# One fused four-stage kernel: the second product of a block one slot later, and the state tile's norm and the mix with it

## The chip, the cores and the metric

The kernel runs on one core of a Trainium2 chip. Five engines work from queues of their own: PE (TensorE, matrix products), DVE (VectorE), ACT (ScalarE), POOL (GpSimd) and SP (SyncE, which issues most DMAs). They wait for one another by semaphores only. The metric is the device time of one execution in microseconds; the median of three runs before the change is 1872.74 us, from 1871.04 to 1874.75.

## The reference

The input x has 16 images of 512 x 512. Four stages are added to it one after the other:

```
x = x + stencil(x)            # zX*lap_x + zY*lap_y + zR*x*(1-x)
x = x + adapter1(x)           # layernorm(x + relu(x Wd + bd) Wu + bu) * g + b, weights picked per image
x = x + adapter2(x)           # the same form, another set of weights
x = x + recurrence(x)         # over the 16 images in order:
    h    = layernorm(gelu(z[l] W1 + b1))          # 512 -> 2048
    phi  = layernorm(h W2 + b2)                   # 2048 -> 512
    s    = (1 - a) * s + a * phi[l]
    every 4th l:  s = layernorm(gelu([s, s two layers back] Wt + bt))     # the mix
```

Each image is one layer l of the recurrence. The first three stages of an image don't depend on the recurrence; only the state s does.

## The kernel before, in words

**Tiles and precision.** A layer has four tiles of 128 tokens (n = 4 l + j), and the 2048 hidden columns are taken in four chunks of 512 (fc). One pair (n, fc) is a block q = 4 n + fc; there are 256. Each product is made from two halves in f16, a high one and a low one, in three terms, so a 512 x 512 product of a tile is 12 matmuls of 128 x 512.

**A block.** The first product of block q (`up_block`, line 1006; matmuls in lines 1019 and 1021) fills hp, one of two PSUM banks. ACT (`hidden`, line 631) takes the gelu in place, copies the high half to hs (f16) and takes the square sum; DVE (`hidden`, line 775) writes the low half, which ends the reading of hp and is counted by lo_done. SP (`turn_hidden`, line 432) transposes hs with a DMA into ht, a ring of four. The second product (`down_block`, line 1023; line 1033) multiplies ht by W2 and adds the four chunks of a tile into phi, one of two PSUM banks. There are two hs buffers, so ACT's copy of block q waits for the transpose of block q-2; the first product of q waits for lo_done of q-2.

**The written order.** Nothing is scheduled at run time. `SLOT` (line 31) is a table from slot number g to events, filled by `place_front`, `place_lap`, `place_tile`, `place_mix`. Every engine walks the slots in the same order (`for g in sorted(SLOT)`) and does what is its part of each event. In slot g PE does the first product of block g, then the events of slot g, then the second product of block g-2. A layer has 16 slots.

**Events of a layer's slots** (numbers within the layer): D, the adapter's down product, in slots 3 and 10 on PE, with relu on ACT and zs on DVE; U, its up product, in slots 4 to 7 and 11 to 14 on PE, with a norm on DVE and a reciprocal root on POOL; T0 to T2, turns (ACT high half and DVE low half into hl, SP transposes) for the next image; LP and L0, the stencil's laps, two rows in slots 7 to 9 and two in slots 14 to 16, on POOL (lines 509) and then DVE; LX, seven loads of the next image on SP, in slot 1; SA, the hidden norm's sums, in slot 4 j + 5.

**Events of a tile's state.** PA (DVE reads phi, statistics, first half of the norm; POOL the root and the factor), PB (DVE adds to s; POOL adds s to the result), ST (SP stores). In a mix layer also T4 (turn of s), XS (ACT copy), MX (the mix product on PE, 25 matmuls), MA (gelu), MN and MB (norm).

Of the kernel before, what the change touches and what calls it, by code (L numbers as in the profile page):

```python
# [23 lines left out]
NTILE = L * NT  # L24
NQ = NTILE * FB
TAIL = 16

SLOT = {g: [] for g in range(-9, NQ + TAIL)}


def is_mix(n):
    return n // NT % EVERY == EVERY - 1
# [69 lines left out]
def place_tile(n):  # L105
    l, j = divmod(n, NT)
    at = lambda c, *events: SLOT[NT * n + c].extend(events)
    if j == 0:
        at(2, ("AB", l))
    at(5, ("SA", n))  # L110
    at(6, ("PA", n))
    at(7, ("PB", n))
    if l % EVERY == 1:
        at((9, 16, 17, 14)[j], ("T", 3, l, j))
    if not is_mix(n):
        at(9, ("ST", n))


def place_mix(n):
    l, j = divmod(n, NT)  # L120
    at = lambda c, *events: SLOT[NT * n + c].extend(events)
    at(8, ("T", 4, l, j), ("XS", n))
    at(10, ("MX", n))
    c = int(n == NTILE - 2)
    at(11 + c, ("MA", n))
    at(12 + c, ("MN", n))
    at(13 + c, ("MB", n))
    at(15 + c, ("ST", n))


# [8 lines left out]
for _n in range(NTILE):  # L139
    place_tile(_n)  # L140
for _n in filter(is_mix, range(NTILE)):
    place_mix(_n)
# [44 lines left out]
def build(nc, x, zx, zy, zr, id1, id2, alpha, dn_w1, dn_b1, up_w1, up_b1, ln_g1, ln_b1,  # L187
# [6 lines left out]
    with ExitStack() as ctx:  # L194
# [111 lines left out]
        def wait(eng, s_, value):  # L306

            if value > 0:
                eng.wait_ge(s_, value)
# [197 lines left out]
        def _(pool):  # L507
# [9 lines left out]
            def event(e):  # L517
# [5 lines left out]
                if e[0] == "XG":  # L523
                    _, y_, m, j = e
                    pool.wait_ge(vec_ld, (2 * m + y_ + 1) * 32)
                    if y_ == 0:
                        pool.wait_ge(l0x, m * NT + j + 1)
                        free_xr(m, j)
                    else:
                        pool.wait_ge(tlo_done, TURN[1, m, j] + 1)  # L530
                    tt(xr[:, m % 2, j], turn_src(y_, m, j), vec_of(2 * m + y_)[:, 1], ALU.add, xg_done)
                if e[0] == "U":
                    _, y_, m, j = e
                    i = UP[y_, m, j]
                    pool.wait_ge(mvf_done, i + 1)
                    wait(pool, xn_done, i)
                    rstd(rs, mv[:, 1:2], eps, i * 2, rsf_done)
# [89 lines left out]
        def _(act):  # L627
# [20 lines left out]
            def event(e):  # L648
# [44 lines left out]
                if e[0] == "D":  # L693
                    _, y_, m, j = e
                    w, i, cols = 2 * m + y_, DOWN[e[1:]], tile_cols(j)
                    z = fp[:, BANK[e], 0:cols.stop - cols.start]
                    act.wait_ge(dn_done, i + 1)
                    act.wait_ge(ubr_ld, (w + 1) * 48)
                    act.activation(z, z, ACT.Relu, bias=dnb[:, w % 2:w % 2 + 1], scale=1.0 / WS).then_inc(relu_done, 1)
                    act.wait_ge(relu_done, i + 1)  # L700
                    if w == 1:
                        act.wait_ge(up_done, UP[0, 0, j] + 1)
                    elif w > 1:
                        act.wait_ge(up_done, ups_of(w - 1))
                    copy(zs[:, 0, cols], z, zhi_done)
# [276 lines left out]
        def _(pe):  # L982
# [23 lines left out]
            def up_block(q):  # L1006

                n, fc = divmod(q, FB)
                l, j = divmod(n, NT)
                if fc == 0:  # L1010
                    wait_turn(pe, 2, l, j)
                if q == 0:
                    pe.wait_ge(s_w1l, NT)
                    pe.wait_ge(s_b1, 1)
                wait(pe, lo_done, q - 1)
                cols, h = slice(fc * D, (fc + 1) * D), hp[:, q % 2]
                for k in range(NT):
                    for u, v in ((0, 0), (0, 1), (1, 0)):
                        pe.matmul(h, x3t[:, u, k, j * P:(j + 1) * P], w1s[:, v, k, cols],  # L1019
                                  start=(k == 0 and u == 0 and v == 0), stop=False)  # L1020
                pe.matmul(h, ones[:, 0], b1r[:, cols], start=False, stop=True).then_inc(w1_done, 1)  # L1021

            def down_block(q):

                n, fc = divmod(q, FB)
                pe.wait_ge(ht_ld[q % 4], 16 * (q // 4 + 1))
                if fc == 0:
                    wait(pe, y2_done, n - 1)
                if q < FB:
                    pe.wait_ge(s_wsl, fc + 1)  # L1030
                for k in range(NT):
                    for t, (u, v) in enumerate(((0, 0), (0, 1), (1, 0))):
                        last = pe.matmul(phi[:, n % 2], ht[:, q % 4, u, k], w2s[:, v, NT * fc + k],  # L1033
                                         start=(fc == 0 and k == 0 and t == 0),
                                         stop=(fc == FB - 1 and k == NT - 1 and t == 2))
                last.then_inc(w2_done, 1)
# [58 lines left out]
            for g in sorted(SLOT):  # L1095
                if 0 <= g < NQ:
                    up_block(g)
                for e in SLOT[g]:
                    event(e)
                if 2 <= g < NQ + 2:  # L1100
                    down_block(g - 2)


_INS = ['x', 'condB_zX', 'condB_zY', 'condB_zR', 'itok_B_0_6', 'itok_B_0_8', 'condB_alphaparams',
# [21 lines left out]
```

## Time and profile before

| | us |
|---|---|
| median of three runs | 1872.74 |
| the profiled execution | 1874.01 |
| its span, first instruction to last | 1872.0 |
| PE busy | 1716.3 |
| DVE busy | 1358.9 |
| POOL busy | 835.1 |
| ACT busy | 788.8 |

The profile is of one execution, with times in microseconds from the start of its span. An engine's idle time is counted in front of the instruction that had to wait, with the releaser that ended it. An engine with much idle time is no cost by itself; idle time of PE, which is busy for most of the span, is the candidate. PE's matmuls are pipelined: 12 of 512 columns that follow each other start 0.2165 us apart at the full clock.

### The profile page before, as it was taken

Reading aid. Unit: us, or ns where it says so; the run is one execution under the profiler, and the core shown is the slowest. Engines: PE = TensorE matmul, PEld = TensorE weight load, DVE = VectorE, ACT = ScalarE, POOL = GpSimd, SP = SyncE. Lnnn points to the kernel's source line nnn. Section 1 sums busy time; section 2 is a strip of 40 time slices with the busy share of each in tenths; the row PEclk is TensorE's granted clock in tenths of the full one; section 3 lists DMA queues with packets and bytes.
Section 4 is the critical chain, followed back from the end, with each engine's and each line's share of the span. In section 5 each row is a group of like instructions: output and inputs, shape, how many; then the busy total and the mean of one; then the engine's idle time right before and its main releaser. Section 6 shows DMA issues by size and latency. Waiting matters only on the chain.

```text
span 1872.0 us, 25553 instructions
## 1 busy us (share of the span) xinstructions
PE 1716.3 (92%) x7805; PEld 759.7 (41%) x7805; DVE 1358.9 (73%) x2036; ACT 788.8 (42%) x1780; POOL 835.1 (45%) x1068
## 2 busy tenths in 40 slices
PE   1658879999999999999999999999999999999997
PEld 0223334443444444444444444444444444444443
DVE  4787668788676877868676786868678686867433
ACT  2354434444434344444344434445444444444332
POOL 2274345444444644445444454545444453543212
PEclk9879989999999999999999999999999999999999
DMA  8335655655546465565646455565645556555422
GB/s 282 85 64 129 140 124 111 138 113 111 123 89 137 106 129 108 106 132 113 141 97 139 86 103 129 113 147 119 134 92 99 119 110 141 108 108 101 85 55 52
DMA packets 563988, 216.22 MB, mean 116 GB/s; under 512 B 516328, under 2 KB 532744, under 8 KB 561162
## 3 DMA queue, kind: packets, MB, share of 16 engines
q1 hardware_dynamic: 560732, 207.23, 52.3%
q10 hardware_dynamic: 3120, 7.37, 1.1%
q8 instruction: 62, 1.02, 0.2%
q14 instruction: 74, 0.61, 0.1%
HBM read 71.91 MB, written 16.78 MB: 47 GB/s over the span
## 4 chain that ended last, share of the span: by engine, by line
PE 37%; DVE 25%; issue 13%; POOL 13%; DMA 7%; ACT 4%; SPq 1%; DVEq 0%; POOLq 0%; ACTq 0%
PE hp L1019 14%; PE phi L1033 13%; POOL tiny L509 5%; DMA late<-late 5%; DVE late L769 5%; PE fp L1090 4%; DVE tiny L804 4%; DVE y L769 3%; DVE xr L769 3%; POOL lh L509 3%; DVE hl L769 2%; PE fp L1000 2%; POOL x L509 2%; POOL la L509 2%; ACT hl L629 2%
## 5 line engine op out<-in xcount | busy, mean ns | idle before, releaser
L1033 PE MATMUL phi<-w2s,late 128*128 128x512 f16 x3072 | 713.5, 382 | 38.3 <-DMA late<-late 37.8
L1019 PE MATMUL hp<-w1s,x3t 128*128 128x512 f16 x3072 | 709.9, 381 | 24.2 <-DVE late L769 22.3
L509 POOL TENSOR_TENSOR tiny<-tiny 128x1 f32<-128x1 f32 x544 | 272.6, 501 | 879.5 <-DVE tiny L773 626.1
L1033 PEld LDWEIGHTS phi<-w2s,late 128*128 128x128 f16 x3072 | 299.3, 99 | 417.6 <-DMA late<-late 58.8
L1019 PEld LDWEIGHTS hp<-w1s,x3t 128*128 128x128 f16 x3072 | 298.8, 98 | 398.3 <-DVE late L769 35.0
L637 ACT ACTIVATE hp<-hp 128x512 f32<-128x512 f32 x256 | 148.9, 582 | 423.4 <-PE hp L1021 422.8
L629 ACT ACTIVATE hl<-xr 128x512 f16<-128x512 f32 x128 | 80.5, 629 | 360.2 <-DVE xr L769 360.2
L769 DVE SCALAR_TENSOR_TENSOR late<-hp,late 128x512 f16<-128x512 f32 x256 | 174.5, 682 | 69.3 <-ACT late L643 69.1
L769 DVE SCALAR_TENSOR_TENSOR xr<-y,tiny,xr 128x512 f32<-128x512 f32 x128 | 172.3, 1346 | 71.1 <-POOL tiny L509 71.1
L629 ACT ACTIVATE late<-hp 128x512 f16<-128x512 f32 x256 | 153.0, 598 | 57.4 <-DMA late<-late 50.2
L643 ACT ACTIVATE late<-hp 128x512 f16<-128x512 f32 x256 | 151.4, 591 | 0.0
L769 DVE SCALAR_TENSOR_TENSOR y<-fp,xr 128x512 f32<-128x512 f32 x128 | 87.7, 685 | 63.1 <-PE fp L1072 62.8
L769 DVE SCALAR_TENSOR_TENSOR la<-x,coef,la 128x512 f32<-128x512 f32 x64 | 65.7, 1027 | 79.1 <-POOL la L509 79.0
L769 DVE SCALAR_TENSOR_TENSOR hl<-xr,hl 128x512 f16<-128x512 f32 x128 | 106.2, 830 | 16.2 <-ACT hl L629 8.8
L1000 PE MATMUL fp<-ft,ws 128*128 128x512 f16 (+1 forms) x396 | 84.0, 363 | 35.8 <-DMA ft<-hl 35.8
L509 POOL TENSOR_TENSOR xr<-x,vec 128x512 f32<-128x512 f32 x64 | 97.3, 1522 | 40.0 <-DMA vec<-in_L_cond_ln_b 22.6
L509 POOL TENSOR_TENSOR lh<-xin 128x510 f32<-128x510 f32 x120 | 114.6, 973 | 0.0
L509 POOL TENSOR_TENSOR xr<-xr,late 128x512 f32<-128x512 f32 x52 | 67.9, 1306 | 103.2 <-DVE late L769 85.7
L1072 PE MATMUL fp<-ws,zs 128*128 128x512 f16 x372 | 103.2, 387 | 0.0
L769 DVE SCALAR_TENSOR_TENSOR y<-y,tiny,vec 128x512 f32<-128x512 f32 x124 | 96.8, 780 | 4.4
L1021 PE MATMUL hp<-b1r,ones 128*128 128x512 f16 x256 | 97.0, 379 | 0.0
L769 DVE SCALAR_TENSOR_TENSOR zs<-fp,zs 128x512 f16<-128x512 f32 (+1 forms) x38 | 22.8, 600 | 98.9 <-ACT zs L629 98.9
(122 smaller groups left out, 1709.2 us busy)
## 6 DMA issues: line engine op xcount, KB each, us to landing
xin<-in_x SPq DMA_DIRECT2D x16, 1024.0 KB
out<-xr SPq DMA_DIRECT2D x48, 256.0 KB, 3.0
wraw<-in_L_cond_W SPq DMA_DIRECT2D x32, 256.0 KB, 2.8
xin<-in_x SPq DMA_DIRECT2D x32, 252.0 KB
wraw<-in_L_cond_down_w SPq DMA_DIRECT2D x16, 256.0 KB, 2.7
wraw<-in_L_cond_up_w SPq DMA_DIRECT2D x16, 256.0 KB, 3.4
vec<-in_L_cond_ln_g SPq DMA_DIRECT2D x16, 256.0 KB, 3.9
vec<-in_L_cond_ln_b SPq DMA_DIRECT2D x16, 256.0 KB, 4.7
```

Source lines behind the costliest of these rows:

```text
L509: pool.tensor_tensor(out_, a, b, op).then_inc(done, 1)
L629: act.activation(out_, in_, ACT.Copy, scale=scale).then_inc(done, 1)
L637: act.activation(h, h, ACT.Gelu, scale=1.0 / WS, accum_out=hst[:, n % 2, 0, fc:fc + 1])\
L643: act.activation(hs[:, b, 1], h, ACT.Square, accum_out=hst[:, n % 2, 1, fc:fc + 1]).then_inc(sq_done, 1)
L769: dve.scalar_tensor_tensor(out_, a, sc, b, op0, op1).then_inc(done, 1)
L804: dve.bn_stats(bn, y[:, :]).then_inc(bnf_done, 1)
L1000: last = pe.matmul(out_, lhs(u, a), rhs(v, b), start=(q == 0 and t == 0), stop=(q == n - 1 and t == 2))
L1019: pe.matmul(h, x3t[:, u, k, j * P:(j + 1) * P], w1s[:, v, k, cols], start=(k == 0 and u == 0 and v == 0), stop=False)
L1021: pe.matmul(h, ones[:, 0], b1r[:, cols], start=False, stop=True).then_inc(w1_done, 1)
L1033: last = pe.matmul(phi[:, n % 2], ht[:, q % 4, u, k], w2s[:, v, NT * fc + k], start=(fc == 0 and k == 0 and t == 0), stop=(fc == FB - 1 an ...
L1072: last = pe.matmul(bank, zs[:, u, j * P:(j + 1) * P], ws_of(w)[:, v, 1], start=False, stop=(u == 1))
L1090: last = pe.matmul(fp[:, 3], left, wts[:, v, NT * h + k], start=False, stop=(h == 0 and k == NT - 1 and t == 2))
```

## The change

A constant LAG of 3 takes the place of the 2 in PE's loop, so the second product of block q stands in slot q+3 (before: q+2). The events that need its result move by one slot: PA from 6 to 7, PB from 7 to 8 and, in mix layers, T4, XS, MX, MA, MN, MB by one each. The store ST, the sums SA and the turn T3 stay. No buffer, wait or operation is added or removed.

```diff
--- before.py
+++ after.py
@@ -24,6 +24,8 @@
 NTILE = L * NT
 NQ = NTILE * FB
 TAIL = 16
+
+LAG = 3
 
 
 
@@ -108,8 +110,8 @@
     if j == 0:
         at(2, ("AB", l))
     at(5, ("SA", n))
-    at(6, ("PA", n))
-    at(7, ("PB", n))
+    at(7, ("PA", n))
+    at(8, ("PB", n))
     if l % EVERY == 1:
         at((9, 16, 17, 14)[j], ("T", 3, l, j))
     if not is_mix(n):
@@ -119,12 +121,12 @@
 def place_mix(n):
     l, j = divmod(n, NT)
     at = lambda c, *events: SLOT[NT * n + c].extend(events)
-    at(8, ("T", 4, l, j), ("XS", n))
-    at(10, ("MX", n))
+    at(9, ("T", 4, l, j), ("XS", n))
+    at(11, ("MX", n))
     c = int(n == NTILE - 2)
-    at(11 + c, ("MA", n))
-    at(12 + c, ("MN", n))
-    at(13 + c, ("MB", n))
+    at(12 + c, ("MA", n))
+    at(13 + c, ("MN", n))
+    at(14 + c, ("MB", n))
     at(15 + c, ("ST", n))
 
 
@@ -1097,8 +1099,8 @@
                     up_block(g)
                 for e in SLOT[g]:
                     event(e)
-                if 2 <= g < NQ + 2:
-                    down_block(g - 2)
+                if LAG <= g < NQ + LAG:
+                    down_block(g - LAG)
 
 
 _INS = ['x', 'condB_zX', 'condB_zY', 'condB_zR', 'itok_B_0_6', 'itok_B_0_8', 'condB_alphaparams',
```

What moves on PE is seen by the wait of the second product. The place is slots 2 and 3 of a layer (the boundary shown in the rows below as 689 to 705 us has the same order): hp is the first product, fp<-ft,ws the adapter's down product, phi the second product, with ht_ld the landing that it waits for. Before:

```order
L1019 MATMUL hp<-w1s,x3t 128x512 [waits lo_done]
L1019 MATMUL hp<-w1s,x3t 128x512 x11
L1021 MATMUL hp<-b1r,ones 128x512
L1033 MATMUL phi<-w2s,late 128x512 [waits y2_done,ht_ld0]
L1033 MATMUL phi<-w2s,late 128x512 x11
L1019 MATMUL hp<-w1s,x3t 128x512 [waits lo_done]
L1019 MATMUL hp<-w1s,x3t 128x512 x11
L1021 MATMUL hp<-b1r,ones 128x512
L1000 MATMUL fp<-ft,ws 128x512 [waits xt_ld1,xt_ld0,wc_lo,yf_done]
L1000 MATMUL fp<-ft,ws 128x512 x11
L1033 MATMUL phi<-w2s,late 128x512 [waits ht_ld1]
```

After:

```order
L1021 MATMUL hp<-w1s,x3t 128x512 [waits lo_done]
L1021 MATMUL hp<-w1s,x3t 128x512 x11
L1023 MATMUL hp<-b1r,ones 128x512
L1035 MATMUL phi<-w2s,late 128x512 [waits ht_ld3]
L1035 MATMUL phi<-w2s,late 128x512 x11
L1021 MATMUL hp<-w1s,x3t 128x512 [waits lo_done]
L1021 MATMUL hp<-w1s,x3t 128x512 x11
L1023 MATMUL hp<-b1r,ones 128x512
L1002 MATMUL fp<-ft,ws 128x512 [waits xt_ld1,xt_ld0,wc_lo,yf_done]
L1002 MATMUL fp<-ft,ws 128x512 x11
L1035 MATMUL phi<-w2s,late 128x512 [waits y2_done,ht_ld0]
```

In slot 2 the second product waited for the landing in ring place 0 (the block whose first product was two slots back) and now for place 3, the block before that; the one for place 0 stands in slot 3, behind the next first product and the adapter's down product.

On POOL the place is slots 13 to 0 of an ordinary layer. tiny<-tiny are the reciprocal roots (two operations each) and tiny<-tiny,coef the factor at the end of PA; x, lh and la are one lap row; xr<-xr,late is PB's addition. Before:

```order
L509 TENSOR_TENSOR tiny<-tiny 128x1 x6
L509 TENSOR_TENSOR tiny<-tiny,coef 128x1
L509 TENSOR_TENSOR tiny<-tiny 128x1 x2
L509 TENSOR_TENSOR x<-xin 128x512
L509 TENSOR_TENSOR lh<-xin 128x510
L509 TENSOR_TENSOR lh<-xin 128x2
L509 TENSOR_TENSOR la<-la,xin 128x512
L509 TENSOR_TENSOR xr<-xr,late 128x512
L509 TENSOR_TENSOR x<-xin 128x512
```

After:

```order
L511 TENSOR_TENSOR tiny<-tiny 128x1 x6
L511 TENSOR_TENSOR x<-xin 128x512
L511 TENSOR_TENSOR lh<-xin 128x510
L511 TENSOR_TENSOR lh<-xin 128x2
L511 TENSOR_TENSOR la<-la,xin 128x512
L511 TENSOR_TENSOR tiny<-tiny 128x1 x2
L511 TENSOR_TENSOR tiny<-tiny,coef 128x1
L511 TENSOR_TENSOR x<-xin 128x512
L511 TENSOR_TENSOR lh<-xin 128x510
L511 TENSOR_TENSOR lh<-xin 128x2
L511 TENSOR_TENSOR la<-la,xin 128x512
L511 TENSOR_TENSOR xr<-xr,late 128x512
```

Before, PA's root and factor stood in slot 14 ahead of both lap rows, and PB's addition between them. Afterwards PA's three operations stand between the two lap rows, and PB's addition behind the second.

On DVE the place is slots 14 to 0. late<-hp is the low half of a block, la and x are a lap row, late<-phi to late<-late,tiny,rows is PA, late<-late,tiny is PB, hl are turns. Before, from the low half of slot 14's block:

```order
L769 SCALAR_TENSOR_TENSOR late<-hp,late 128x512
L769 SCALAR_TENSOR_TENSOR la<-x,coef,la 128x512
L769 SCALAR_TENSOR_TENSOR x<-lh,coef,la 128x512
L769 SCALAR_TENSOR_TENSOR late<-late,tiny 128x512
L769 SCALAR_TENSOR_TENSOR late<-hp,late 128x512
L769 SCALAR_TENSOR_TENSOR hl<-xr,hl 128x512
L769 SCALAR_TENSOR_TENSOR hl<-x,hl 128x512
L769 SCALAR_TENSOR_TENSOR la<-x,coef,la 128x512
L769 SCALAR_TENSOR_TENSOR x<-lh,coef,la 128x512
L769 SCALAR_TENSOR_TENSOR late<-hp,late 128x512
```

After:

```order
L771 SCALAR_TENSOR_TENSOR x<-lh,coef,la 128x512
L771 SCALAR_TENSOR_TENSOR late<-phi,tiny,rows 128x512
L901 BN_STATS tiny<-late 128x6
L775 BN_AGGR tiny<-tiny 128x2
L771 SCALAR_TENSOR_TENSOR late<-late,tiny,rows 128x512
L771 SCALAR_TENSOR_TENSOR late<-hp,late 128x512
L771 SCALAR_TENSOR_TENSOR hl<-xr,hl 128x512
L771 SCALAR_TENSOR_TENSOR hl<-x,hl 128x512
L771 SCALAR_TENSOR_TENSOR la<-x,coef,la 128x512
L771 SCALAR_TENSOR_TENSOR x<-lh,coef,la 128x512
L771 SCALAR_TENSOR_TENSOR late<-late,tiny 128x512
L771 SCALAR_TENSOR_TENSOR late<-hp,late 128x512
```

PB stood between lap row 2 and the next low half. Now PA stands there, and PB stands between lap row 3 and the low half behind it.

## Rows read from the trace of the kernel before

**Rows 1.** The page: busy time, share of the span, instructions of each engine.

```profile
PE 1716.3 (92%) x7805; PEld 759.7 (41%) x7805; DVE 1358.9 (73%) x2036; ACT 788.8 (42%) x1780; POOL 835.1 (45%) x1068
```

**Rows 2.** Waits of PE: engine, line, releaser: us in total, times, longest.

```profile
PE fp L1070 <- DVE zs L769: 41.6, 8, 13.2
PE phi L1033 <- DMA late<-late: 37.8, 30, 3.5
PE fp L1000 <- DMA ft<-hl: 35.8, 1, 35.8
PE hp L1019 <- DVE late L769: 22.3, 22, 5.8
```

**Rows 3.** The same view from 245 us to the end.

```profile
PE phi L1033 <- DMA late<-late: 33.8, 28, 3.5
PE hp L1019 <- DVE late L769: 18.5, 19, 5.8
```

**Rows 4.** Timeline of PE, slots 2 and 3: start us, us, engine line op, idle before.

```profile
689.35 2.76 PE L1019 MATMUL hp<-w1s,x3t 128*128 128x512 f16 x12 [0.65 <-DVE late L769]
691.95 0.38 PE L1021 MATMUL hp<-b1r,ones 128*128 128x512 f16 x1
693.84 2.76 PE L1033 MATMUL phi<-w2s,late 128*128 128x512 f16 x12 [1.51 <-DMA late<-late]
696.44 2.75 PE L1019 MATMUL hp<-w1s,x3t 128*128 128x512 f16 x12
...
702.79 2.76 PE L1033 MATMUL phi<-w2s,late 128*128 128x512 f16 x12 [0.79 <-DMA late<-late]
```

**Rows 5.** Timeline of SP in the same stretch.

```profile
693.02 2.72 SPq L369 DMA_DIRECT2D xin<-in_x  x7
...
696.26 1.49 SPq L436 DMA_TRANSPOSE late<-late  x1
```

**Rows 6.** Timeline of ACT in the same stretch.

```profile
703.11 0.60 ACT L629 ACTIVATE late<-hp 128x512 f16<-128x512 f32 x1 [2.97 <-DMA late<-late]
```

**Rows 7.** Busy time by stretch: us, PE, PEld, DVE, ACT, POOL, PEclk, DMA, GB/s.

```profile
468.00:472.00 4.00, 4.00 (x12) 1.45 (x11) 3.83 (x5) 2.13 (x5) 2.47 (x4) 0.57 0.97 342
```

**Rows 8.** Timeline of DVE, slots 14 to 1 of the next boundary.

```profile
772.33 0.75 DVE L769 SCALAR_TENSOR_TENSOR late<-phi,tiny,rows 128x512 f32<-128x512 f32 x1
...
774.82 0.68 DVE L769 SCALAR_TENSOR_TENSOR y<-fp,xr 128x512 f32<-128x512 f32 x1
...
781.83 0.75 DVE L769 SCALAR_TENSOR_TENSOR la<-x,coef,la 128x512 f32<-128x512 f32 x1 [1.71 <-POOL la L509]
...
783.29 0.74 DVE L769 SCALAR_TENSOR_TENSOR late<-late,tiny 128x512 f32<-128x512 f32 x1
783.95 0.68 DVE L769 SCALAR_TENSOR_TENSOR late<-hp,late 128x512 f16<-128x512 f32 x1
...
785.85 1.75 DVE L769 SCALAR_TENSOR_TENSOR hl<-x,hl 128x512 f16<-128x512 f32 x1
789.90 0.75 DVE L769 SCALAR_TENSOR_TENSOR la<-x,coef,la 128x512 f32<-128x512 f32 x1 [2.30 <-POOL la L509]
...
791.36 0.68 DVE L769 SCALAR_TENSOR_TENSOR late<-hp,late 128x512 f16<-128x512 f32 x1
792.14 0.69 DVE L769 SCALAR_TENSOR_TENSOR hl<-x,hl 128x512 f16<-128x512 f32 x1
```

**Rows 9.** Timeline of POOL in the same stretch.

```profile
774.17 1.14 POOL L509 TENSOR_TENSOR tiny<-tiny 128x1 f32<-128x1 f32 x2 [3.81 <-DVE tiny L773]
775.39 0.19 POOL L509 TENSOR_TENSOR tiny<-tiny,coef 128x1 f32<-128x1 f32 x1
...
784.11 1.27 POOL L509 TENSOR_TENSOR xr<-xr,late 128x512 f32<-128x512 f32 x1 [2.32 <-DVE late L769]
```

**Rows 10.** Timeline of PE, slot 2 behind a mix layer.

```profile
578.82 2.76 PE L1019 MATMUL hp<-w1s,x3t 128*128 128x512 f16 x12 [1.88 <-DVE late L769]
```

**Rows 11.** Timeline of DVE, slot 4, the pass that makes zs.

```profile
705.50 0.69 DVE L769 SCALAR_TENSOR_TENSOR zs<-fp,zs 128x512 f16<-128x512 f32 x1 [6.59 <-ACT zs L629]
```


## The prediction

> Words used here: a slot is one step of the written order; 16 slots make a layer. The first product of a slot fills hp (line 1019, bias 1021), the second adds into phi (line 1033) from the transposed hidden block; "lo" is DVE's pass that ends the reading of hp, "ht" the landed transpose. "Slot 2" is the third slot of a layer.
>
> **What bounds the kernel now.** I read the engine shares first: PE is busy for 92% of the span, DVE 73%, POOL 45% [rows 1]. So the time is PE's work plus PE's idle time, and the next view is who PE waits for. Over the whole span four waits matter [rows 2]: 41.6 us in eight waits for zs and 35.8 us in one wait for ft, 37.8 us in 30 waits of the second product for a transpose, 22.3 us in 22 waits of the first product for lo. Asked again from 245 us on, the first two are gone (they belong to the start), and 33.8 us in 28 waits for ht and 18.5 us in 19 waits for lo remain [rows 3]. The change is aimed at the 33.8 us. The third view is PE's timeline at one place where they occur, slots 2 to 4 of a layer [rows 4]: at 693.84 and 702.79 the second product waits 1.51 and 0.79 us. The row understates the loss: after the bias matmul at 691.95 the next matmul normally starts 0.21 us later, and it came 1.89 later, so 1.68 us were lost, 0.17 more than the idle time says.
>
> Why ht is late there: SP issues seven loads of the next image from 693.02 for 2.72 us, and only then, at 696.26, the transpose of the slot before [rows 5]; it is the one that PE's wait at 702.79 ends with. ACT waits for the same landing until 703.11 [rows 6], because the two hidden buffers make slot 3's copy wait for the transpose of slot 1.
>
> **The change, part by part.** No instruction is added or removed. What moves, and what follows from it:
>
> 1. The second product is one slot later. It then has a whole slot more for the transpose: at least one first product (12 matmuls and the bias) and one second product, 2.81 + 2.60 = 5.41 us, from the starts 689.35 to 691.95 plus 0.21, and 693.84 to 696.44 [rows 4]. The longest of the waits is 3.5 us [rows 3], so all 28 go, unless PE runs ahead by more than it now does. Gain: 33.8 + 28 x 0.17 = 38.6 us. The ring of four transposed tiles adds no wait: the transpose of block q needs the second product of q-4, which now stands in slot q-1, ahead of the first product q that the same transpose needs anyway.
>
> 2. Clock. Behind one of the long waits PE's granted clock is 0.57 of full between 468 and 472 us [rows 7], so mostly the 1.2 GHz level of its two: 12 matmuls start in 4 us where 4/0.2165 = 18.5 would, 6.5 x 0.2165 = 1.4 us lost. I count three such tails after 245 us: 4.2 us gained.
>
> 3. What is lost at once. In the start PE waits for zs as before (13.2 us the longest [rows 2]), since other engines set it; behind the last such wait one second product more is left to do: minus 2.60 us. Some of the 28 waits lie in slots 14 to 0, in a stretch whose length the other engines set (next part), and come back there: minus 2, an estimate from their being the small ones. At the end of the program three second products instead of two follow the last first product; PE works through them without a pause, and the chain behind the last one is what it was: nothing.
>
> 4. The norm of the state tile (PA: four DVE passes and three tiny POOL operations; PB: one pass and a POOL addition) and the mix are one slot later. PA moves from slots 2, 6, 10, 14 to 3, 7, 11, 15; PB from 3, 7, 11, 15 to 4, 8, 12, 0. Their work lies beside PE's; what counts is who stands behind them. That is the boundary of two layers. Now, in slot 14 PA takes DVE from 772.33 to 774.82, then the adapter tile's passes follow, POOL makes lap row 2, DVE waits 1.71 us for it (781.83), does PB (783.29), POOL adds (784.11), POOL makes lap row 3, DVE waits 2.30 us for that (789.90), and directly behind it, at 791.36, comes the lo for which the first product of slot 2 waits [rows 8, 9]. ACT is in the same queue. After the change POOL's lap row 3 stands behind PA's tiny operations instead of behind PB's addition, and PB stands between the lap and lo. Between the two laps: PA up to its statistics, 772.33 to 774.17 = 1.84 us, and POOL's three operations, 774.17 to 775.58 = 1.41 us, instead of PB with the addition, 783.29 to 785.38 = 2.09 us: 1.2 us more. PB behind the lap: 783.29 to the next row's 783.95, 0.7 us more. Against this, slot 14 begins its adapter passes without PA, up to 2.49 us earlier; but PA and PB now stand in slots 11 and 12, ahead of the adapter tiles of 11 to 13, and eat most of it; I take 0.6. So lo comes 1.9 - 0.6 = 1.3 us later, between -0.6 and 1.9, and PE waits there already (0.65 us at 689.35 [rows 4]). Eleven of the fourteen boundaries are of this kind: 14 us lost, bounds 7 us gained and 21 lost. Three follow a mix layer. There a third turn (T4) stands beside two others in slot 0, and PE waits 1.88 us for lo (578.82 [rows 10]); that turn moves to the slot behind, and PE has a mix product more in the stretch. I take half of 3 x 2 us back: plus 3, bounds 0 and 6.
>
> 5. A wait that can take the place of the old one: the adapter product of slot 4 needs zs. PE would reach it from 689.35 [rows 4] after three first, two second and one down product (12 matmuls too): 3 x 2.81 + 3 x 2.60 = 16.2, at 705.6. zs ends at 705.50 + 0.69 = 706.2 [rows 11], because ACT, held until 703.11 by the landing of ht, does the relu behind it. So 0.6 us come back here, and less by what lo's delay at slot 2 already took. I take 3 us for all layers, bounds 0 and 12.
>
> Sum: 38.6 + 4.2 - 2.6 - 2 - 14 + 3 - 3 = 24 us. The profiled execution took 1874.0 us (span 1872.0 and 2.0 around it), 1.3 above the median of the three runs, inside their range. 1874.0 - 24 = 1850, and 1849 against the median.
>
> A rule to weigh. DVE's pass hl<-x takes 1.75 us at 785.85, while POOL runs the lap, and 0.69 at 792.14, while POOL is idle [rows 8]. By the Trainium skill (GPSIMD Engine Reference, section 8, Key points) POOL shares its SBUF interfaces with VectorE, and DVE instructions with two SBUF inputs contend; hl<-x is one, and the rows agree. PB is one too. In slots 8 and 0 POOL waits for PB and can't disturb it; in slots 4 and 12 POOL may be at its shift addition then. Its result of its own is the second rival.
>
> **The rivals.**
> - Full gain. The boundary is covered (the 2.49 us of slot 14 come through), the slot 4 wait stays away, the mix boundaries give 6: 38.6 + 4.2 - 2.6 - 2 + 6 = 44, so 1830. For it: the waits for lo are short, 0.65 us. Against: DVE already idles there for POOL twice.
> - Contended PB. If PB takes 1.75 instead of 0.74 us in slot 12, it delays the adapter tiles of 12 to 14 and the whole boundary by 1.0 us more: 11 x 1.0 = 11 us, so 1860 (the 1.75 us is that of hl<-x [rows 8]; the rule beside it is the one above). For it: that pass. Against: POOL's shift can be done before PB comes.
> - The wait only moves. ACT's copy still waits for the transpose two slots back [rows 6], and what PE no longer waits for at phi it waits for at zs and lo: half of the 24 us, 1861; if all of it, or if transposes are later than the 5.41 us of new room, no change, 1873. Against the latter: 3.5 is the longest.
> - Slower. POOL and DVE hand the lap rows to and fro. In slot 8 lap row 1 follows row 0 on POOL directly now; afterwards PB's addition stands between them, and it waits for PB, which waits behind DVE's two passes on row 0: 781.83 to 783.29, PB to 784.11, addition 1.27, together 3.5 us more before row 1 [rows 8, 9]; at the boundary 1.9. If all 5.4 us reached PE in 14 layers, that would be 76 us. It decides from (38.6 + 4.2 - 2.6 - 2) / 14 = 2.7 us a layer; with 3.5 a layer, 49 - 38 = 11 slower: 1885. For it: DVE's idle time for the lap (1.71 and 2.30 us) shows no reserve on POOL's side. Against: the lo of slot 9, behind row 1, is needed only in slot 11, two slots and a down product later.
>
> **The numbers.** Forecast 1849, chance 0.47, its own range 1838 to 1862; full gain 0.14; contended PB 0.11; moved in part 0.10, wholly or no effect 0.07; slower 0.11. The time 1849 us is that of the forecast. The range 1831 to 1872 leaves out the lower half of the full gain and the slower case. A difference of 0.2% (3.7 us) is about what can be told from none: faster means below 1869.0. Faster: 0.47 + 0.14 + 0.11, and 0.08 of the wait moved in part, 0.80; within 0.2%: the other 0.02 and 0.07, 0.09; slower: 0.11.
>
> **What the changed profile would show.** Step 1 is right if the waits of the second product for its transpose fall from 37.8 us to below 8, with 0 to 3 us at the first and last blocks. Step 2: no stretch below full clock after 300 us. Step 4: waits of the first product for lo grow from 22.3 to about 30 to 38 us, at slot 2 of ordinary layers, with DVE's order lap, PA, lo at slot 15 and POOL's row 3 behind the tiny operations; above 60 us the slower rival decides, and slot 11 would show it. Step 5: the adapter's waits for zs show a few rows of under 2 us after 245 us. The forecast fails if the waits for ht stay above 20 us, or if lo's grow by as much as ht's fall.

## The result and the profile after

The changed kernel took 1844.24 us (median of four runs, 1843.44 to 1844.96), the kernel before 1872.74 (median of three runs; a fourth of 6435.83 us is left out): a ratio of 0.9848, 95% interval 0.9836 to 0.9859. The forecast was 1849, range 1831 to 1872. The profiled execution of after took 1844.96 us, its span is 1842.4, 29.6 less than before. Code lines below are two higher than before (1019 is 1021, 1033 is 1035).

The page's busy times answer [rows 1]; the same work is done, in less time:

```profile
PE 1706.4 (93%) x7805; PEld 761.4 (41%) x7805; DVE 1343.8 (73%) x2036; ACT 792.3 (43%) x1780; POOL 823.9 (45%) x1068
```

Waits of PE over the whole span (engine, line, releaser: us, times, longest), against [rows 2]:

```profile
PE fp L1072 <- DVE zs L771: 50.6, 17, 13.2
PE fp L1002 <- DMA ft<-hl: 35.5, 1, 35.5
PE hp L1021 <- DVE late L771: 32.6, 23, 7.6
```

and from 245 us to the end, against [rows 3]:

```profile
PE hp L1021 <- DVE late L771: 21.4, 18, 7.6
PE fp L1072 <- DVE zs L771: 9.8, 9, 3.5
PE fp L1085 <- DVE late L771: 2.6, 1, 2.6
```

No row of the second product waiting for its transpose is left (33.8 us before). New is the adapter's wait for zs, 9.8 us; the wait for lo grew by 2.9.

PE's timeline from slot 2 to slot 4 (start, us, instruction, idle before), against [rows 4]:

```profile
681.88 2.76 PE L1021 MATMUL hp<-w1s,x3t 128*128 128x512 f16 x12 [0.96 <-DVE late L771]
684.48 0.38 PE L1023 MATMUL hp<-b1r,ones 128*128 128x512 f16 x1
684.69 2.75 PE L1035 MATMUL phi<-w2s,late 128*128 128x512 f16 x12
687.28 2.75 PE L1021 MATMUL hp<-w1s,x3t 128*128 128x512 f16 x12
...
692.68 2.75 PE L1035 MATMUL phi<-w2s,late 128*128 128x512 f16 x12
...
699.13 0.39 PE L1072 MATMUL fp<-ubs,ones 128*128 128x512 f16 x1 [0.89 <-DVE zs L771]
```

The second products at 684.69 and 692.68 start at once. In slot 4 PE is stopped by zs. SP and ACT show why, against [rows 5, 6]; first SP, then ACT:

```profile
686.06 2.66 SPq L371 DMA_DIRECT2D xin<-in_x  x7
...
689.24 1.46 SPq L438 DMA_TRANSPOSE late<-late  x1
```

```profile
695.99 0.60 ACT L631 ACTIVATE late<-hp 128x512 f16<-128x512 f32 x1 [5.01 <-DMA late<-late]
...
697.05 0.66 ACT L701 ACTIVATE fp<-fp,tiny 128x512 f32<-128x512 f32 x1
697.75 0.60 ACT L631 ACTIVATE zs<-fp 128x512 f16<-128x512 f32 x1
```

The transpose behind the seven loads of the next image still lands late: it is issued at 689.24, and ACT goes on at 695.99. PE no longer needs it at once, but ACT's copy does, and the relu and zs stand behind that copy.

The boundary of two layers on DVE, against [rows 8]:

```profile
769.91 0.75 DVE L771 SCALAR_TENSOR_TENSOR la<-x,coef,la 128x512 f32<-128x512 f32 x1 [1.70 <-POOL la L511]
...
771.37 0.74 DVE L771 SCALAR_TENSOR_TENSOR late<-phi,tiny,rows 128x512 f32<-128x512 f32 x1
...
775.08 1.75 DVE L771 SCALAR_TENSOR_TENSOR hl<-x,hl 128x512 f16<-128x512 f32 x1
779.14 0.75 DVE L771 SCALAR_TENSOR_TENSOR la<-x,coef,la 128x512 f32<-128x512 f32 x1 [2.31 <-POOL la L511]
...
780.60 0.75 DVE L771 SCALAR_TENSOR_TENSOR late<-late,tiny 128x512 f32<-128x512 f32 x1
781.26 0.68 DVE L771 SCALAR_TENSOR_TENSOR late<-hp,late 128x512 f16<-128x512 f32 x1
```

and on POOL, against [rows 9]:

```profile
773.21 1.14 POOL L511 TENSOR_TENSOR tiny<-tiny 128x1 f32<-128x1 f32 x2 [3.33 <-DVE tiny L775]
774.43 0.19 POOL L511 TENSOR_TENSOR tiny<-tiny,coef 128x1 f32<-128x1 f32 x1
774.57 1.72 POOL L511 TENSOR_TENSOR x<-xin 128x512 f32<-128x512 f32 x1
```

From lap row 2 to lap row 3 on DVE it is 9.23 us (769.91 to 779.14), before 8.07; from row 3 to lo 2.12 (to 781.26), before 1.46. The stretch whose clock was 0.57 before [rows 7] runs at full clock (us, busy time of PE, PEld, DVE, ACT, POOL with instructions, clock, DMA share, GB/s):

```profile
468.00:472.00 4.00, 4.00 (x20) 1.83 (x19) 3.47 (x6) 1.61 (x4) 1.01 (x2) 1.00 1.00 271
```

Where the 29.6 us came from: PE's last wait of the start, for lo in slot 1 of the second image's layer, ends at 245.56 us before and at 245.22 after. From there on the starts of PE's matmuls are compared. What a step is longer than 0.2165 us is its gap; a gap over 0.3 us counts as a wait. Eight and more gaps of about 0.2 us in a row are a stretch at half clock (the 1.2 GHz level): there the granted clock reads 0.52 to 0.66, and at the single gaps of 0.1 to 0.3 us 1.00.

| gap on PE | before | after | change | forecast |
|---|---|---|---|---|
| second product, for ht | 38.4 | 0 | -38.4 | -38.6, 2 of it back |
| stretches at half clock | 6.9 | 4.3 | -2.6 | -4.2 |
| single gaps of 0.1 to 0.3 us | 3.3 | 0.6 | -2.8 | 0 |
| first product, for lo, ordinary layers | 9.1 | 16.5 | +7.4 | +14 |
| first product, for lo, slot 2 behind a mix | 6.5 | 0 | -6.5 | -3 |
| adapter, slot 4, for zs | 0 | 11.2 | +11.2 | +3 |
| left behind the start: one second product | | | +2.6 | +2.6 |
| end of the last wait of the start | 245.6 | 245.2 | -0.3 | 0 |

These sum to -29.4 us, and smaller gaps give the other 0.2. The last wait of the start itself is longer after (7.8 us for 6.0), but only because PE comes to it earlier. Of the 17 single gaps before, ten stand at matmuls of the second product.

### The profile page after: what moved, and what is told of

Its sections match the earlier page's. It is cut to its first block, busy times and chain, and to the rows that moved or that the text cites. A ratio compares the mean times of both kernels' runs of the same rounds, so it can differ in the third digit from the quotient of the medians.

```text
span 1842.4 us, 25553 instructions
## 1 busy us (share of the span) xinstructions
PE 1706.4 (93%) x7805; PEld 761.4 (41%) x7805; DVE 1343.8 (73%) x2036; ACT 792.3 (43%) x1780; POOL 823.9 (45%) x1068
## 4 chain that ended last, share of the span: by engine, by line
PE 41%; DVE 21%; POOL 12%; issue 11%; DMA 7%; SPq 4%; ACT 3%; DVEq 0%; POOLq 0%; ACTq 0%
PE phi L1035 16%; PE hp L1021 15%; DMA late<-late 5%; DVE late L771 4%; POOL tiny L511 4%; PE fp L1092 4%; DVE tiny L806 3%; POOL lh L511 3%; DVE y L771 3%; DVE xr L771 2%; POOL x L511 2%; DVE hl L771 2%; PE fp L1002 2%; POOL la L511 2%; PE fp L1074 2%
## 5 line engine op out<-in xcount | busy, mean ns | idle before, releaser
L1021 PE MATMUL hp<-w1s,x3t 128*128 128x512 f16 x3072 | 713.5, 382 | 34.1 <-DVE late L771 32.6
L1035 PE MATMUL phi<-w2s,late 128*128 128x512 f16 x3072 | 705.7, 380 | 0.0
L511 POOL TENSOR_TENSOR tiny<-tiny 128x1 f32<-128x1 f32 x544 | 263.9, 485 | 739.3 <-DVE tiny L775 511.4
L631 ACT ACTIVATE late<-hp 128x512 f16<-128x512 f32 x256 | 153.0, 598 | 85.3 <-DMA late<-late 78.1
L771 DVE SCALAR_TENSOR_TENSOR la<-x,coef,la 128x512 f32<-128x512 f32 x64 | 56.0, 875 | 106.2 <-POOL la L511 106.1
L511 POOL TENSOR_TENSOR lh<-xin 128x510 f32<-128x510 f32 x120 | 110.8, 942 | 0.0
L771 DVE SCALAR_TENSOR_TENSOR hl<-xr,hl 128x512 f16<-128x512 f32 x128 | 97.1, 758 | 15.7 <-ACT hl L631 8.3
L511 POOL TENSOR_TENSOR xr<-x,vec 128x512 f32<-128x512 f32 x64 | 88.2, 1379 | 45.0 <-DMA vec<-in_L_cond_ln_b 26.7
L806 DVE BATCH_NORM_STATS2 tiny<-y 128x6 f32<-128x512 f32 x128 | 88.9, 695 | 4.4
```

Of the source, the lines that this page charges most:

```text
L511: pool.tensor_tensor(out_, a, b, op).then_inc(done, 1)
L631: act.activation(out_, in_, ACT.Copy, scale=scale).then_inc(done, 1)
L771: dve.scalar_tensor_tensor(out_, a, sc, b, op0, op1).then_inc(done, 1)
L806: dve.bn_stats(bn, y[:, :]).then_inc(bnf_done, 1)
```

## Experiments

Labels name runs; each time stands against the kernel before of the same session (medians 1871.8 to 1875.2), with a 95% interval of the ratio. "Waits" are PE's from 245 us on.

**The two halves of the change.** Only the lag (the rest of the order as before):

```diff
-                if 2 <= g < NQ + 2:
-                    down_block(g - 2)
+                if 3 <= g < NQ + 3:
+                    down_block(g - 3)
```

> Only PE's part of the change: the second product three slots behind, while the norm of the state tile (PA, PB) and the mix stay in their old slots. PA then stands on DVE in the same slot in which PE makes the last second product it reads. Theory A (the room in front of the transpose is the gain, and the events had to follow because DVE would wait for PE): PE's wait for the transposes is 0 to 3 us in all, but DVE waits for phi at most of the 64 PA, some 1 to 4 us each (1.8 us in total before), lo is late behind it, PE's waits for lo and zs grow above 60 us, and the time is 1885 to 1960. Rival B (PE's order is all that counts, DVE has reserve): DVE's wait stays beside other work and the time is that of the full change, 1840 to 1850.

Measured: 1958.12 us, 1.0445 [1.0428, 1.0462]. The waits of DVE (whole span) show the mechanism:

```profile
DVE late L769 <- PE phi L1033: 93.4, 20, 10.8
```

Before, this row is 1.8 us. DVE takes up PA in slot 2, but PE makes the last product that PA reads only at the end of that slot. Everything behind PA on DVE stands meanwhile, lo among it: PE's waits for lo are 88.7 us in 66 rows, and for zs 17.8 in 22. DVE's waits are fewer and longer than expected, 20 of up to 10.8 us. The events have to move with the lag.

Only the events (after, with the lag put back to 2):

```diff
-LAG = 3
+LAG = 2
```

> Only the events' part: PA, PB and the mix one slot later, the second product two slots behind as before. Theory A: the waits for transposes stay near 38 us; the three waits of 2 us behind mix layers go (minus 6), the boundaries of ordinary layers cost about 8 us in waits for lo, as in the full change; time 1868 to 1882. Rival B (the moved DVE and POOL work is what brings lo and the transposes in time): the waits for transposes fall below 20 us and the time to 1840 to 1858.

Measured: 1862.97 us, 0.9946 [0.9928, 0.9963]; waits for ht 31.4 us in 23 rows, for lo 18.5 in 16. Faster than I had expected: the moved norm and mix don't cost by themselves. The span is 11.0 us shorter than before; by the starts 3.5 of that are stretches at half clock (3.4 for 6.9), 3.2 single gaps and 3.2 waits for ht, while the waits for lo are level. With the lag on top the span falls from 1861.0 to 1842.4.

Only the fourth turn of a mix layer (T4 with its copy XS, slot 8 to slot 9):

```diff
-    at(8, ("T", 4, l, j), ("XS", n))
+    at(9, ("T", 4, l, j), ("XS", n))
```

> The kernel before with only the mix turn T4 and its copy XS one slot later (slot 9 instead of 8, so slot 1 of the next layer instead of slot 0 for the third tile); all else as before. Theory: three turns in slot 0 share two hl buffers, the third waits for a transpose to land and holds ACT's gelu and DVE's lo; without it the three waits of PE of about 2 us behind mix layers go: 1866 to 1870, and the waits for lo fall by 5 to 6.5 us. Rival: those waits went in the full change because PA and MN left slots 14 and 16, so T4 alone changes less than 2 us: 1871 to 1874.

Measured: 1870.44 us, 0.9979 [0.9966, 0.9992]; waits for lo 11.6 us, 6.9 less than before, and 2.8 us new, of the mix product for its own turn. By the starts no wait for lo is left in slot 2 behind a mix layer, so T4 in slot 0 was the whole of the 6.5 us that PE lost there. The time fell by 4.2 us only, 0.4 short of the theory's range, since the mix product's waits take part of it back.

The kernel after once more, as a control beside the next runs:

> The changed kernel once more, unaltered, as the measure for the three beside it: 1842 to 1847.

Measured: 1844.62 us, 0.9841 [0.982, 0.9862].

**The loads of the next image**, moved from slot 1 to slot 3, in the kernel before and in after:

```diff
-    at((-2 - b, 5)[m - 1] if m < 3 else 1, ("LX", m))
+    at((-2 - b, 5)[m - 1] if m < 3 else 3, ("LX", m))
```

> The kernel before with only the next image's seven loads issued in slot 3 instead of slot 1 (for all layers from the third image on). Theory (the transposes of slots 0 and 1 are late because SP issues the loads ahead of them and the loads take the DMA engines): PE's waits for transposes fall from 37.8 us to 10 to 22 us, time 1848 to 1862. Rival (they are late because lo is late, the loads only happen to be there): waits for transposes stay above 30 us, time 1868 to 1876. Third possibility: the loads in slot 3 delay the transposes of slots 2 and 3 as much, and the waits only move to slots 4 and 5.

In before: 1865.64 us, 0.9956 [0.9939, 0.9972]; waits for ht 26.6 us in 21 rows. By the starts, those of slot 3 are all gone (9.4 us before), those of slot 2 stayed (24.1 us, before 23.3). The time lies between the ranges of theory and rival. So the cause I had given for late transposes, the seven loads, is the cause in slot 3 only.

> The changed kernel with the next image's seven loads issued in slot 3 instead of slot 1. Theory (step 5 of the prediction: in slot 3 ACT's copy is held by the late transpose of slot 1, relu and zs stand behind it, and PE waits for zs in slot 4): ACT's wait for transposes falls from 78 us to below 40 us, PE's waits for zs after 245 us fall from 9.8 us to below 3.5, time 1833 to 1838. Rival (zs is late for another reason, the adapter's down product or ACT's own queue): waits for zs stay above 7 us, time 1842 to 1847.

In after: 1832.78 us, 0.9782 [0.9765, 0.98]. No wait for zs is left, and ACT's waits for ht fall from 78.1 us to:

```profile
ACT late L631 <- DMA late<-late: 19.8, 20, 2.6
```

That is the new wait of after named by what causes it: loads, then transpose, then ACT's copy, then zs.

**The order of the lap on POOL.** In slots 8 and 15 the lap row is made ahead of the state's work, in after, without and with the moved loads:

```diff
+                kinds_of = [("XG",), ("T",), ("SA", "PA", "PB", "MN", "MB"), ("U",), ("LP", "CP")]
+                if g > 0 and g % 16 in (8, 15):
+                    kinds_of.insert(2, kinds_of.pop())
```

> The changed kernel with one change of POOL's order: in slots 8 and 15 of a layer the lap row comes ahead of PB's addition (slot 8) and of PA's root and factor (slot 15), so POOL makes two lap rows without waiting for DVE between them. Theory (step 4: the wait for lo in slots 1 and 2 of ordinary layers is the hand-over of lap rows between POOL and DVE): PE's waits for lo after 245 us fall from 21.4 us to 8 to 14 (the one of 7.6 us at the start stays), time 1832 to 1840. Rival (DVE passes beside POOL's lap take longer, as hl<-x does with 1.75 instead of 0.69 us, and PA's root comes later): lo is as late as before, time 1842 to 1850.

Lap alone: 1857.80 us, 0.9924 [0.9899, 0.995]: 13 us slower than after, against the forecast. The waits:

```profile
PE fp L1075 <- DVE zs L774: 23.1, 10, 3.5
PE hp L1024 <- DVE late L774: 12.3, 10, 7.9
PE fp L1005 <- DVE ws L774: 3.5, 7, 0.5
```

The wait for lo fell as expected, and PE, now earlier at slot 4, waits there for zs instead, 23.1 us for 9.8. zs hangs on the landing of a transpose behind the loads, and PE coming earlier doesn't move that. The profiled execution's span is 9.8 us longer than that of after. By the starts 9.0 of this are three rows: 10.1 less for lo, 13.5 more for zs, and 5.6 of new waits of the down product D, mostly for ws. Why zs came later by more than PE gained is not shown.

> Both edits in the changed kernel: loads in slot 3 and the lap rows first. If the two waits are independent the gains add up: 1823 to 1834. If one wait only hides the other (the wait for zs in slot 4 counts from lo in slot 2), the time is that of the better one, 1832 to 1838.

Both: 1824.07 us, 0.9741 [0.972, 0.9761], the fastest version run. Waits for zs are none, for lo 8.5 us, of which 7.9 are the first one. By the starts the waits for lo in slot 2 fall from 14.5 us in e6 to none, so they come from POOL's order, as step 4 of the prediction has it. Between e6 and this version the lap's order gains 6 to 9 us with the loads out of the way, and loses 13 with them in it.

> The run e8 again, beside the two runs of this call, so that they stand against it on the same chip: 1822 to 1829 us.

Again, beside the next two: 1826.50 us, 0.9762 [0.9743, 0.9781].

**Is the third slot of lag needed?** That version with `LAG = 2` (the "gradient loads" in what was expected are the seven image loads):

> The kernel after with the gradient loads of a layer in slot 3 and the rows of the lap made ahead (as in the run e8), but with the second product two slots behind the first again. Theory A: slot 2's wait for the transposed tile does not come from the loads; its up can only start when slot 0's is finished, and the tile then lands later than one first product. It comes back with the shorter lag: PE's waits for ht after 245 us sum to 20 to 30 us (some 11 rows of 2.5), and the time is 1840 to 1856 against some 1824 with three slots. Theory B: the loads and the lap had been the whole cause of late tiles, so that the third slot of lag buys nothing once they are moved: waits for ht under 8 us and 1822 to 1832.

Measured: 1872.96 us, 1.0007 [0.9995, 1.0019], slower than either theory said: all of the gain was gone. From 245 us:

```profile
PE phi L1038 <- DMA late<-late: 35.6, 23, 4.0
PE hp L1024 <- DVE late L774: 6.6, 7, 5.1
```

Of that, 33.0 us by the starts are in slot 2 of the eleven ordinary layers, 3.0 each. In e2, slot 2 has 13.0 us of waits for lo and 21.9 for ht; here none for lo and 33.0 for ht. One end, set elsewhere, stood behind both. SP shows it, around one such place:

```profile
682.57 1.29 SPq L431 DMA_TRANSPOSE ft<-hl  x1
685.21 0.36 SPq L391 DMA_DIRECT2D vec<-in_L_cond_ln_g  x1
685.67 0.38 SPq L391 DMA_DIRECT2D vec<-in_L_cond_ln_b  x1
686.85 0.31 SPq L400 DMA_DIRECT2D ubr<-in_L_cond_up_b  x1
687.25 0.25 SPq L400 DMA_DIRECT2D ubr<-in_L_cond_ln_b  x1
687.68 0.36 SPq L401 DMA_DIRECT2D tiny<-in_L_cond_down_b  x1
688.14 1.25 SPq L438 DMA_TRANSPOSE late<-late  x1
```

DVE's low half of slot 0's block, and PE's second product that needs it:

```profile
683.09 0.68 DVE L774 SCALAR_TENSOR_TENSOR late<-hp,late 128x512 f16<-128x512 f32 x1
```

```profile
691.44 2.76 PE L1038 MATMUL phi<-w2s,late 128*128 128x512 f16 x12 [2.75 <-DMA late<-late]
```

The block is ready at 683.77, and its transpose is issued at 688.14: five small loads stand in front of it on SP. Their addresses are picked at run time; the five DMA issues are 1.66 us of the 4.18 between 683.86 and 688.04, and the rest lies in the gaps ahead of them, where SP loads the index into registers (0.85 and 0.27 us). Behind some of these waits PE also runs at the 1.2 GHz level for a while, as here behind one of 3.07 us that ends at 1122.61 (columns as above):

```profile
1123.00:1127.00 4.00, 4.00 (x13) 1.51 (x11) 2.90 (x6) 2.03 (x5) 0.00 (x0) 0.57 1.02 221
```

There are five such stretches after 300 us, one in e2; the length of the wait alone doesn't decide it, as one of 2.79 us (by the starts, at 1330.5) has such a stretch behind it and one of 2.91 (at 691.4) has none.

So the same kernel, lag 2, with these small loads moved too (LU, LV):

```diff
-    at(2 * (m == 1), ("LV", 2 * m))
-    at(0, ("LU", 2 * m))
+    at(2, ("LV", 2 * m))
+    at(0 if m == 1 else -2, ("LU", 2 * m))
```

> The run e9 (second product two slots behind, gradient loads in slot 3, lap rows made ahead) with one thing more: the small per-image loads that SP issues in slot 0 are moved, the bias rows (ubr and the down bias) to slot 14 of the layer before, the two norm vectors (vec) to slot 2. Theory A: slot 2's wait for the transpose comes from SP's order. In e9 the low half of slot 0's block ends at 683.77 us, but SP issues its transpose only at 688.14, behind these loads, which hold SP from 683.86 on. Without them in front the transpose is issued some 4 us earlier and lands before PE wants it at 688.7: the waits for ht after 245 us fall from 35.6 to under 12 us and the time from 1873 to 1830 to 1845. Theory B: the wait is the bare way from low half to landed transpose, or ACT's queue, and the loads only fill SP's idle time: waits for ht stay at 28 to 36 us and the time at 1862 to 1876.

Measured: 1828.79 us, 0.9769 [0.9752, 0.9787]. The waits from 245 us:

```profile
PE hp L1024 <- DVE late L774: 6.9, 9, 5.0
PE phi L1038 <- DMA late<-late: 4.2, 11, 1.4
PE fp L1005 <- DVE ws L774: 3.5, 7, 0.5
```

and DVE's low half, then SP at the same place of the layer:

```profile
672.13 0.68 DVE L774 SCALAR_TENSOR_TENSOR late<-hp,late 128x512 f16<-128x512 f32 x1
```

```profile
671.62 1.29 SPq L431 DMA_TRANSPOSE ft<-hl  x1
673.00 2.07 SPq L438 DMA_TRANSPOSE late<-late  x1
```

The low half ends at 672.81 and the transpose follows at 673.00. The waits for ht fell as theory A said, the time a little further. One edit to SP's order takes away 44 us; in the profiled executions it is 42.3, of which by the starts 33.3 are waits for ht and 8.2 stretches at half clock. With it, lag 2 stands at 0.9769 and lag 3 (without it) at 0.9741 and 0.9762; the intervals overlap. In this version the third slot is a cover for SP's order; where that order is put right, it has little or no use for it. Lag 3 and these loads moved together were not run, nor was the kernel before with only these loads moved.

**A wait of D for ws.** The small weight copy CW one slot earlier, in the fastest version:

```diff
-    at(1, ("CW", 2 * m))
+    at(0 if m > 1 else 1, ("CW", 2 * m))
```

> As the run e8, with the small weight copy of the second and later blocks made in slot 0 of its layer's turn instead of slot 1. Theory A: the waits of D for ws that stand in e8 (3.5 us in 7 rows after 245 us) end because the copy comes a slot too late; they go, and the time is 1819 to 1823. Theory B: the copy now stands ahead of the ups of slots 0 and 1 and holds up the first product behind it: waits for lo rise by 3 us or more above e8's 8.5, and the time is 1824 to 1830.

Measured: 1825.10 us, 0.9749 [0.973, 0.9768], no difference, and the row for ws is as before, 3.5 us in 7. By the starts, those seven waits are in slot 10, whose copy is the other one, in slot 8: I had moved the wrong copy, and theory A was not tested. What theory B feared did not come: waits for lo are 8.9 us for 8.5.

## Why the prediction held, and where it didn't

The time came out 5 us below the forecast, in its own range. Step by step:

1. **The waits for ht** go: right, 28 rows to none, 38.4 us by the starts against 38.6. Its account of why ht was late was incomplete. The seven loads [rows 5] explain slot 3 (9.4 us, e4). Slot 2 had 23.3 us and another cause; the other 5.7 lie in single small waits of slots 0, 8 to 10 and 15. Two rows of before show it, DVE's low half and SP, for the wait at 693.84:

```profile
688.61 0.68 DVE L769 SCALAR_TENSOR_TENSOR late<-hp,late 128x512 f16<-128x512 f32 x1
```

```profile
687.40 0.36 SPq L389 DMA_DIRECT2D vec<-in_L_cond_ln_g  x1
...
689.90 0.36 SPq L399 DMA_DIRECT2D tiny<-in_L_cond_down_b  x1
690.36 1.25 SPq L436 DMA_TRANSPOSE late<-late  x1
```

The half block is late itself, behind the lap, and its transpose then waits 1.07 us more (689.29 to 690.36) for SP. That this much of the 1.68 us lost there is SP's is read from these rows; it was not tried on the kernel before alone. The prediction quoted SP's rows from 693 us on, behind the transpose that ended the first of the two waits [rows 4].

2. **Clock**: 2.6 us against 4.2. The three stretches went, 4.9 us in all, and there is none after 300 us, as said. But a new one of 1.6 us stands behind the wait for zs that ends at 274.1, and the one at 246 us is 0.7 longer; the step left out what a wait at another place would do to the clock. Nor are the waits for ht the whole reason: e2 lost two of the three stretches too, with waits of 3.2 and 2.6 us still in front of their places.

3. **Lost at once**: one second product more behind the start is left to do, 2.6 us, as said, and the last wait of the start ends 0.3 us earlier. The 2 us put down for waits that come back in slots 14 to 0 did not show.

4. **Boundary**: the two delays have the predicted sizes (1.16 us between the lap rows for 1.2; 0.66 from row 3 to lo for 0.7). What failed is what comes back, 0.6 us: PE's wait at slot 2 grew from 6.7 to 13.6 us over eleven boundaries, 0.6 each, so about 1.2 of the 1.8 come back, and the term is 7 where I took 14. The mix boundaries gave all of their 6.5 us, not half; e3 shows that T4's place alone does it. That the moved events cost by themselves, 11 us in the prediction, is not so: with the lag left at 2 (e2) the span is 11 us shorter than before.

5. **zs**: 11.2 us where I took 3, inside the bounds of 0 to 12. The step took one place (0.6 us; now 0.89 by its row) for all layers and set lo's delay against it. The waits run up to 3.5 us, and e6 shows what sets them: the loads ahead of the transpose that ACT waits for.

The misses of steps 4 and 5 cancel in part: against the terms 15.2 us are better, at the boundaries (6.6 and 3.5), in single gaps (2.8), the 2 us and the start (0.3), and 10 are worse, in zs (8.2), the clock (1.6) and ht (0.2); so the close time is partly luck. That waits for lo would reach 30 to 38 us over the span was met (32.6), though with the two parts differing from mine.

**The rivals.** Contended PB is out: PB's pass is 745 ns in the mean of its 64, before 750:

```profile
L771 DVE SCALAR_TENSOR_TENSOR late<-late,tiny 128x512 f32<-128x512 f32 x64 | 47.7, 745 | 0.8 <-POOL tiny L511 0.8
```

By the Trainium skill (GPSIMD Engine Reference, section 8, Key points) DVE instructions with two SBUF inputs contend with POOL. The trace agrees where the two do meet: at 775.08 hl<-x is 1.75 us long, where 0.69 is its usual time, and POOL's x at 774.57 is 1.72, where 1.26 is usual. "The wait only moves" is true of about 11 us. "Slower" by the lap's hand-over did not come: lo's waits are far from 60 us, and slot 11 has none. The full gain, 1830, did not come; with the loads moved too, e6 comes within 3 us of it.

**The ring.** The prediction said that four transposed tiles add no wait. SP has one all the same, of its whole span:

```profile
SPq L311 <- PE phi L1035: 9.9, 4, 4.0
```

There are four of them, none before, and they cost nothing: behind each of them the same transpose waits several us more for lo. The first, for one, is over at 590.50, and SP issues the transpose only at 599.53, when lo is there.

## What to carry to other kernels

When a consumer waits for a DMA, read the issuing queue backwards from the issue of that very transfer to the moment its source was ready; what stands between is the first suspect, and moving it may do more (44 us from e9 to e11) than giving the consumer another slot (18 us between e2 and after). A consumer's lag and the events that read its result move together: the lag alone lost 84 us. And a wait taken away in one place is worth only what the next one leaves: the same edit to POOL's order lost 13 us ahead of the load edit and gained 6 to 9 behind it.

## What the runs showed of the hardware

Small loads whose address is picked at run time hold SP for far longer than their issues: in e9 4.18 us for five issues of 1.66 us in all, with loads of the index into registers (0.85 and 0.27 us) in the gaps. The 256 transposes of hidden blocks in after land 3.2 us after their issue in the median, the slowest after 11.3. The one issued right behind the seven image loads at 689.24 took 6.4 us, one behind five small loads 3.3 us (e9, 688.14), and one right behind the two norm vectors' loads 5.8 us (e11, 682.29).
